# A two-layer model on one core: the feed-forward loop's gate products and the third layer norm moved to other places

### What is the reference?

```
x = x + L0_attn(layernorm(x))     # input product, linear scan over time, output product
x = x + L0_ffn(layernorm(x))      # below
x = x + L1_attn(layernorm(x))     # 16 heads, top-64 of 528 scores, softmax, mixing of heads
x = x + L1_ffn(layernorm(x))      # shared part and 8 experts, top 2

def fp4_quant_dequant(x):         # blocks of 16 along the last axis
    scale = max(max(|xb|) / 6, 1e-12)
    xn = xb / scale
    q = GRID[searchsorted(MID, |xn|)] * sign(xn) * scale      # grid 0 .5 1 1.5 2 3 4 6
L0_ffn: h = silu(q(x) @ q(w_gate).T) * (q(x) @ q(w_up).T);  y = q(h) @ q(w_down).T      # 352 hidden units
layernorm: (x - mean) / sqrt(var + 1e-5)
```

### What was edited?

The loop: `quantise` is cut into `quant_scale` (up to L679), `quant_step` (L682, L684) and `quant_round` (L686 to L690). Between the first two VectorE multiplies tiles 0 and 1 of the next batch, between the second and the third tiles 2 and 3, and the residual add of the batch before comes there too. TensorE makes tiles 2 and 3 of batch b+1, a mix, and tiles 0 and 1 of batch b+2 ahead of the down projection of batch b. The last batch's down projection uses other banks.

The third norm: batch 0's goes through the loop (mean after the second down projection, centring, variance, diagonal and product around the third batch). Keys and scores of head 0 and keys of head 1 come ahead of the last down projection. The other three batches have their means ahead of attention's steps and in step -2 (TensorE's loop over g now begins at -2), squares and centring in step -2, variances in step -1; there one root over all three on ScalarE, and their diagonals are made by GpSimd with three products of 128x512; the wide products (TensorE) and the normed products (VectorE) come at the end of step 0. TensorE waits for them ahead of step 1's work. GpSimd no longer waits for `ln_out`.

```diff
+        diag3 = [turned[:, i, :] for i in (6, 0, 1, 2)]
+        ln3_bank = [bG, bF, bG, bI]
 # TensorE
+            def down(b):
+                banks, out = ((bE, bF, bG), bE) if b < B - 1 else ((bF, bG, bI), bH)
                 pe.wait_ge(sem("hq_ready"), b + 1)
+                if 0 < b < B - 1:
+                    pe.wait_ge(sem("res_ready"), B + b)
                 for k, (o, n) in enumerate(FCH):
+                    if b == 2 and k == 2:
+                        pe.wait_ge(sem("ln_out"), 2 * B + 1)
...
-            pe.wait_ge(sem("ln_out"), 3 * B)
-            for g in range(-4, HEADS + 1):
+            gate_up(0, range(TT))
+            mix(1)
+            gate_up(1, (0, 1))
+            for b in range(B):
+                if b < B - 1:
+                    gate_up(b + 1, (2, 3))
+                if b == 2:
+                    var3(0)
+                if b < B - 1:
+                    mix(1)
+                if b == 2:
+                    wide3(0)
+                if b < B - 2:
+                    gate_up(b + 2, (0, 1))
+                if b == B - 1:
+                    pe.wait_ge(sem("mix_copied"), 10)
+                    pe.wait_ge(sem("ln_out"), 2 * B + 1)
+                    pe.wait_ge(sem("res_ready"), B + b)
+                    keys(0)
+                    pe.wait_ge(sem("h_tok_done"), TT * B)
+                    scores(0)
+                    keys(1)
+                down(b)
+                if b == 1:
+                    mean3(0)
+            mean3(1)
+            mean3(2)
+            for g in range(-2, HEADS + 1):
+                if g == -1:
+                    for b in range(1, B):
+                        var3(b)
+                if g == 1:
+                    pe.wait_ge(sem("ln_out"), 3 * B)
...
+                if g == -2:
+                    mean3(3)
+                if g == 0:
+                    for b in range(1, B):
+                        wide3(b)
 # ScalarE
+            silus(0, range(TT))
+            mix_copy(1)
+            silus(1, (0, 1))
+            for b in range(B):
+                if b < B - 1:
+                    silus(b + 1, (2, 3))
+                if b == 2:
+                    squares(2, (0,))
+                if b < B - 1:
+                    mix_copy(1)
+                if b == 2:
+                    diagonals(2, (0,))
+                if b < B - 2:
+                    silus(b + 2, (0, 1))
+                if b == B - 1:
+                    key_copy(0)
+                hidden_copies(b)
+            for g in range(-2, HEADS + 1):
...
+                if g == -2:
+                    squares(2, range(1, B))
+                if g == -1:
+                    act.wait_ge(sem("ln_inv"), 3 * B)
+                    nc.scalar.activation(rstd[:, TT:], rstd[:, TT:], ACT.Sqrt).then_inc(sem("ln_root"), 1)
 # VectorE
+            hidden(0, range(TT))
+            for b in range(B):
+                h_all, n_all = h_tok[b].rearrange("p t f -> p (t f)"), TT * FI
+                dve.drain()
+                quant_scale(h_all, n_all)
+                if b < B - 1:
+                    hidden(b + 1, (0, 1))
+                if b == 2:
+                    centre3(0)
+                quant_step(h_all, n_all)
+                if b < B - 1:
+                    hidden(b + 1, (2, 3))
                 if b:
                     down_add(b - 1)
+                if b == 2:
+                    deviation(2, 0, ln3_bank[0])
+                quant_round(h_all, n_all).then_inc(sem("hq_ready"), 1)
+                if b == 2:
+                    normed(2, 0, ln3_bank[0])
...
+                if g == -2:
+                    down_add(B - 1)
+                    for b in range(1, B):
+                        centre3(b)
+                if g == -1:
+                    for b in range(1, B):
+                        deviation(2, b, ln3_bank[b])
+                if g == 0:
+                    for b in range(1, B):
+                        normed(2, b, ln3_bank[b])
 # GpSimd
-            pool.wait_ge(sem("ln_out"), 3 * B)
...
+                if g == -1:
+                    pool.wait_ge(sem("ln_root"), 1)
+                    for b in range(1, B):
+                        Gp.tensor_tensor(diag3[b].rearrange("p (t n) -> p t n", t=TT), ident[:, :].unsqueeze(1).broadcast_to((P, TT, P)),
+                                         rstd[:, TT * b:TT * b + TT].unsqueeze(2).broadcast_to((P, TT, P)), ALU.mult).then_inc(sem("ln_diag"), 1)
```

More of the change, by code:

```diff
@@ L309, in _, with gate_up @@
                     mix(1)
-            def gate_up(b):
+            def gate_up(b, tiles):
                 pe.wait_ge(sem("xqT_copied"), b + 1)
-                for t in range(TT):
+                for t in tiles:
                     i = TT * b + t
@@ L318, in gate_up, with mean3 @@
                     mm(quad[2 + i % 2][:, 0:FI], sq[:, b, t * P:t * P + P], guT[:, 1, :], start=True, stop=True).then_inc(sem("gu_done"), 1)
[L320 to L325, removed]
+            def mean3(b):
+                pe.wait_ge(sem("res_ready"), B + b + 1)
+                mm(ln3_bank[b], mean_w[:, :], xr[:, b, :], start=True, stop=True).then_inc(sem("ln_mean"), 1)
@@ new lines, in var3, with wide3 @@
+            def var3(b):
+                pe.wait_ge(sem("ln_sq"), 2 * B + b + 1)
+                for t in range(TT):
+                    last = mm(ln3_bank[b][:, t:t + 1], sq[:, b, t * P:t * P + P], mean_w[:, 0:1], start=True, stop=True)
+                last.then_inc(sem("ln_var"), 1)
+            def wide3(b):
+                pe.wait_ge(sem("ln_diag"), 2 * B + b + 1)
+                mm(ln3_bank[b], ones_w[:, :], diag3[b], start=True, stop=True).then_inc(sem("ln_wide"), 1)
+            def down(b):
+                banks, out = ((bE, bF, bG), bE) if b < B - 1 else ((bF, bG, bI), bH)
@@ L340, in _ @@
-            deviations(2)
-            pe.wait_ge(sem("mix_copied"), 10)
             def keys(g):
@@ L678, in quantise, with quant_step @@
                 dve.drain()
-                V.tensor_tensor(blocks, blocks, rc.unsqueeze(2).broadcast_to((rows, g, QB)), ALU.mult)
+                V.tensor_tensor(blocks, blocks, rc.unsqueeze(2).broadcast_to(whole), ALU.mult)
                 dve.drain()
+            def quant_step(view, n):
+                blocks, mx, rc, e, whole = quant_parts(view, n)
                 V.tensor_scalar(e.bitcast(I32), view.bitcast(I32), 0x7F800000, None, ALU.bitwise_and)
@@ L685, in quantise, with quant_round @@
                 dve.drain()
+            def quant_round(view, n):
+                blocks, mx, rc, e, whole = quant_parts(view, n)
                 V.tensor_tensor(view, view, e, ALU.add)
@@ L689, in quantise @@
                 dve.drain()
-                return V.tensor_tensor(blocks, blocks, mx.unsqueeze(2).broadcast_to((rows, g, QB)), ALU.mult)
+                return V.tensor_tensor(blocks, blocks, mx.unsqueeze(2).broadcast_to(whole), ALU.mult)
+            def quantise(view, n):
+                quant_scale(view, n)
+                quant_step(view, n)
+                return quant_round(view, n)
             V.memset(mean_w[:, :], 1.0 / D)
@@ L746, in down_add, with centre3, hidden @@
                 dve.wait_ge(sem("down_done"), b + 1)
-                V.tensor_tensor(xr[:, b, :], xr[:, b, :], bE[:, :], ALU.add).then_inc(sem("res_ready"), 1)
-            for b in range(B):
-                for t in range(TT):
+                V.tensor_tensor(xr[:, b, :], xr[:, b, :], (bE if b < B - 1 else bH)[:, :], ALU.add).then_inc(sem("res_ready"), 1)
+            def centre3(b):
+                dve.wait_ge(sem("ln_mean"), 2 * B + b + 1)
+                V.tensor_tensor(xc[:, b, :], xr[:, b, :], ln3_bank[b], ALU.subtract).then_inc(sem("ln_xc"), 1)
+            def hidden(b, tiles):
+                for t in tiles:
                     i = TT * b + t
```

66 lines of the change are left out of this document (27 added, 39 removed).

### Where does the old version spend its time?

How to read it: one execution, slowest core, us unless ns; L and a number is a source line. 1 busy time by engine, 2 the same in 40 slices (tenths; PEclk the granted TensorE clock), 3 DMA queues, 4 the chain that set the end, 5 groups by cost and what they waited for, 6 DMA issues and landing times.

```text
span 1108.8 us, 16210 instructions
## 1 busy us (share of the span) xinstructions
PE 958.9 (86%) x4177; PEld 595.4 (54%) x4177; DVE 887.2 (80%) x2862; ACT 746.1 (67%) x1947; POOL 554.5 (50%) x1183
## 2 busy tenths in 40 slices
PE   8749678769999898999998999978989777999998
PEld 4234335426666666666666666655656555533333
DVE  5958687549999998999998999988999994354444
ACT  5022112369999998999998999977999793412221
POOL 5907551026767775767666676754666561000000
PEclk9968889889999999999999999989999998799999
DMA  7000000000000000000000000000000000000000
GB/s 233 1 0 1 0 0 1 1 0 2 1 2 2 2 1 1 1 2 1 2 2 1 2 1 2 2 1 1 2 1 2 1 2 1 1 0 10 9 10 10
DMA packets 5533, 8.81 MB, mean 8 GB/s; under 512 B 1632, under 2 KB 3232, under 8 KB 5280
## 3 DMA queue, kind: packets, MB, share of 16 engines
q1 hardware_dynamic: 5408, 7.51, 2.0%
HBM read 6.46 MB, written 1.05 MB: 7 GB/s over the span
## 4 chain that ended last, share of the span: by engine, by line
DVE 53%; PE 25%; issue 10%; ACT 7%; POOL 2%; DVEq 1%; POOLq 1%; ACTq 1%; DMA 0%
DVE Ex L863 11%; DVE top L814 7%; DVE mixed L808 6%; DVE Sx L777 4%; DVE unread L795 3%; DVE yk L886 2%; PE bA L462 2%; PE bBC L462 2%; DVE away L802 2%; PE bBC L463 2%; PE bH L481 2%; PE bFGI L481 2%; PE bFGI L463 2%; PE bFGI L386 2%; ACT unread L584 1%
## 5 line engine op out<-in xcount | busy, mean ns | idle before, releaser
L1073 POOL TENSOR_TENSOR mixed<-Sx,nthr 128x528 f32<-128x528 f32 (+3 forms) x256 | 185.5, 757 | 11.6 <-issue 11.6
L386 PEld LDWEIGHTS bFGI<-spread,Ex 128*128 128x128 f32 x1280 | 155.1, 199 | 65.4 <-POOL spread L1092 63.3
L400 PE MATMUL bH<-turned 128*128 128x512 f32 (+3 forms) x512 | 153.1, 442 | 36.6 <-ACT turned L611 36.3
L386 PE MATMUL bFGI<-spread,Ex 128*128 128x128 f32 x1280 | 164.9, 286 | 22.1 <-POOL spread L1092 22.0
L584 ACT ACTIVATE unread<-Sx,nthr 128x144 bf16<-128x144 f32 (+3 forms) x256 | 144.0, 564 | 23.8 <-POOL nthr L1054 19.8
L400 PEld LDWEIGHTS bH<-turned 128*128 128x128 f32 x512 | 92.0, 189 | 97.0 <-issue 76.7
L592 ACT ACTIVATE unread<-Sx,nthr 128x144 bf16<-128x144 f32 (+3 forms) x256 | 143.4, 566 | 0.0
L863 DVE SCALAR_TENSOR_TENSOR Ex<-mixed,yk,Ex 128x144 f32<-128x144 f32 (+3 forms) x256 | 139.1, 596 | 1.7 <-ACT Ex L603 1.0
L603 ACT ACTIVATE Ex<-Sx,nmax 128x144 f32<-128x144 f32 (+3 forms) x256 | 125.5, 563 | 0.0
L814 DVE MAX8 top<-mixed 128x8 f32<-128x528 f32 (+3 forms) x256 | 110.8, 493 | 0.0
L1092 POOL TENSOR_TENSOR spread<-ident,rinv 128x512 f32<-128x512 f32 x64 | 66.6, 1041 | 87.5 <-DVE rinv L866 87.5
(11 more groups left out here) (282 smaller groups left out, 1886.7 us busy)
## 6 DMA issues: line engine op xcount, KB each, us to landing
xr<-in_xT SPq DMA_DIRECT2D x4, 256.0 KB, 3.6
w_s<-in_w12T SPq DMA_DIRECT2D x1, 1024.0 KB, 6.4
outT<-xc SPq DMA_DIRECT2D x4, 256.0 KB, 2.0
wq_s<-in_WqT SPq DMA_DIRECT2D x1, 512.0 KB, 3.9
wk_s<-in_WkT SPq DMA_DIRECT2D x1, 512.0 KB, 4.4
wv_s<-in_WvT SPq DMA_DIRECT2D x1, 512.0 KB, 4.3
wo_s<-in_Wo SPq DMA_DIRECT2D x1, 512.0 KB, 4.7
w_s<-in_w3T SPq DMA_DIRECT2D x1, 512.0 KB, 6.9
```

What stands on the lines that cost most here:

```text
L386: last = mm(bFGI[:, k * P:k * P + P], Ex[g % 2][:, t, a:a + P], spread[:, t, :], start=True, stop=True)
L400: last = mm(bH[:, jt * P:T], u[:, jt, :], PT[:, at:at + n], start=h + jt == 0, stop=False)
L1073: Gp.tensor_tensor(y[ph][t], Sx[ph][:, t, 0:NT[t]], nthr[ph][1][:, t:t + 1].broadcast_to((P, NT[t])), ALU.add).then_inc(sem("y_ready"), 1)
```

### How fast was the old version?

| | |
|---|---|
| median of 3 runs | 1109.37 us (1109.3 to 1110.75) |
| the profiled execution | 1110.47 us, its span 1108.8 us |
| busy over the span: PE, DVE, ACT, POOL | 86%, 80%, 67%, 50% |
| mean granted TensorE clock | 0.951 |
| feed-forward loop, from the first gate product to the last residual add begun | 126.1 to 213.7 us |
| first key product of attention | 227.4 us |
| last head's softmax scale (L866) | 927.9 us |

### Did it help?

Faster: a run takes 1.2% less time than it did.

The changed kernel took 1094.26 us, median of four runs (1092.78 to 1097.65), the kernel before 1109.34 beside it. The ratio is 0.9877, with a 95% interval of 0.985 to 0.9905: 13.6 us less (0.0123 of 1109.34). The forecast was 1097.3. The profiled run took 1097.65, with a span of 1095.9 where there were 1108.8.

What follows compares the result with a forecast made beforehand. VectorE was taken to bound the kernel, with slack in the loop and third norm. A 19.4 us lead at the key copy, less 4.7, 1.3 and normed-product costs, left 12.1 gained: 1097.3 us, range 1092 to 1104.5.

Steps and rivals of the forecast that it cites:

- second flip: VectorE's second flip in attention, at 256.40 before: forecast at 244.3, 12.1 us earlier, with the loop unchanged from then on.
- Batches 0 to 2: Feed-forward loop: quantising of these batches forecast to end at 153.7, 170.7 and 186.8, with some contention from GpSimd's products.
- round trips: Loop, between quantising parts: VectorE idles for TensorE's tiles and ScalarE's silus, 3.3 us in batch 0, 1.7 in batch 1.
- normed product's wait: Loop, after batch 2's rounding: VectorE waits some 4 us for batch 0's diagonal and wide product, around 187 to 191.
- add of batch 2: Residual add in batch 3, ahead of rounding: 0.6 us and no wait, with rounding ending at 203.8.
- From there to the key copy: Behind the loop: down projection, means, scores, keys, centring and squares until ScalarE's key copy at 217.7, 19.4 us ahead.
- Root, diagonals, second threshold: Attention's start: ScalarE's root and GpSimd's three diagonals delay head 1's threshold and head 0's pick, 4.7 us paid in full.
- The table load: ScalarE's table switches: 1.28 us each without drain; the skill's rule of about 1.38 more each would give 1100.1.
- other phase in attention: Attention's later heads: GpSimd's shifts meet VectorE's keep steps, 0.67 us more per head, about 1140 us; chance 0.07.
- the change that does nothing too: Loop products wait for the mix every batch, 3.3 us idle each, and added attention work eats the rest: 1109; chance 0.03.
- eaten head start: Moved tiles and norm stand behind longer queues in loop and attention's start, leaving 6 us gained: 1103.3; chance 0.16.
- better rival: Loop and attention's start: full TensorE clock and little contention together, 16 us gained: 1093.4; chance 0.10.

Runs made afterwards that it cites:

- later diagonals: Changed kernel with GpSimd's wait for the root and its three diagonals moved behind head 1's second threshold and head 0's pick; ratio to before 0.9821.
- norm in the old loop: Changed kernel with the loop's engine orders of before, no products between quantising parts, and batch 0's wide and normed products late; ratio to before 0.9967.
- loop alone: Kernel before with quantising in parts and gate tiles in pairs, third norm left whole behind the loop; ratio to before 0.9947.
- early mean: Changed kernel with batch 3's mean directly behind those of batches 1 and 2, ahead of head 1's scores and keys; ratio to before 0.9843.
- filler kernel: Changed kernel with four extra, unread 512-column TensorE products in front of batch 0's wide product; ratio to before 0.986.
- normed product later: Changed kernel with batch 0's diagonal and wide product behind batch 2's copies and down projection, its normed product behind batch 3's step; ratio to before 0.9803.
- three orders: Changed kernel with batch 0's wide and normed products later, GpSimd's three diagonals later, and batch 3's mean early; 1087.32 us, ratio to before 0.9804.

### Why was the prediction right?

The forecast, 12.1 us gained, was 1.5 below what was timed, and 0.8 below the span's 12.9. At the second flip, its last step, 10.9 were there; 2.0 came later, which no step of it has. So the steps hold and most of their sizes do, but that the total came within 0.8 is in part luck: the steps fell 1.2 short by the flip, and the 2.0 behind it, which none of them has, made up for that. Point by point:

- **Batches 0 to 2** ended 1.0, 0.8 and 1.0 early. The step was free of contention (0.89 twice, where I had 2.7 together), for GpSimd's eight 512-wide products now ran while VectorE waited, in 9.44 us for 12.12. Rounding took 5.8 and 5.5 for 6.1 and 6.0. The round trips were about right: 2.60 and 0.66 us of idle time in batch 0 for 3.3, and 1.60 and 0.66 in batch 1 for 1.7.
- **The normed product's wait** was mis-sized: 5.41 for 4.0. 1.0 of it is the earlier end of batch 2, which the wait swallows, for the diagonal doesn't hang on it; the rest is the mix, which ran partly at half clock, 5.45 for 3.8, though from an earlier start. The chain behind it (copy, table load, root, four copies, wide product) took what I had for it. The wide product was put in at half clock, and it ran so. TensorE's timeline of the changed kernel:

```profile
180.28 5.45 PE L243 MATMUL bH<-wo_s,mixed 128*128 128x128 f32 x32
189.08 2.07 PE L334 MATMUL bFGI<-turned,ones_w 128*128 128x512 f32 x2 [3.35 <-ACT turned L561]
...
194.40 4.95 PE L349 MATMUL bE<-turned,wdT 128*128 128x512 f32 x6 [0.68 <-ACT turned L601]
```

- **The add of batch 2**, costed as not waited for, waited 0.81: what stands behind the wide product is the down projection, and at half clock it takes 4.95. I wrote that nobody needs it until 197; it came at 199.4. Rounding so ended at 205.0 for 203.8.
- **From there to the key copy** I was 0.5 short: 219.44 for 217.7, of which 1.2 is the loop's. Inside it two errors nearly cancel. Scores and keys ran on, in part at half clock, until 207.3, 2.3 behind the rounding where 0.3 was forecast; the last down projection ran at full clock, and the means behind it too. (This copy is ScalarE's third, not the second as the list of signs has it.)
- **Root, diagonals, second threshold** were 4.4 for 4.7: GpSimd's threshold starts 14.25 behind the key copy (233.69), where it was 9.81. From key copy to flip the lead fell by 6.8, for 7.3 forecast. The later diagonals gave 3.7 back at head 1, and the rows of the tally (3.17) and of the hits (5.05) show who waited.
- **The table load.** Four loads, at 186.19, 222.27, 229.11 and 236.64, each 1.28 us, with the next instruction within 0.02 (229.11 and 1.28, then 230.41). By the Trainium skill (ScalarE: Activation LUTs, What ACT_TABLE_LOAD costs) another 1.38 of drain belongs to each; by that rule the trace disagrees, and the time is not the 1100.1 that it would give.
- **Rivals.** The other phase in attention is out (850.4 for 852.4), the change that does nothing too. The eaten head start is right in one thing, a late diagonal by a slow mix, but the tiles had the room I gave them. The early batches went as the better rival has them, and the half clock kept the rest from following.
- **The first mechanism**, the loop's round trips, was worth less alone than expected (6.7 for 8.5), the norm in the old loop far less (1.2 for 9.7). My sum never needed the split, and would have been wrong on it.

Still open are the last 2.0 us, and why the clock falls during the mix. Of the 2.0, 0.5 lie between the flip and head 1's reciprocal, 1.0 in the two jumps, 0.5 in the output. The loop alone has neither jump (10.43 and 15.48 us for these two steps from head to head, 10.44 and 15.49 before), and every kernel with the norm moved has both jumps (10.08 or 10.09, 14.83 or 14.84), so they come with the norm; how is not shown. The rest is within what profiles differ by: from head 1's reciprocal to the end the loop alone took 839.1, the early mean 837.7, the changed kernel 841.5 and before 843.1.

As to the clock, in the changed kernel it fell with TensorE busy, in the filler kernel, with the same instructions up to that point, it didn't. Stretches with length, busy time of TensorE's matmuls and weight loads, VectorE, ScalarE and GpSimd, clock, DMA share, GB/s; the changed kernel's, then the filler kernel's:

```profile
168.00:180.00 12.00, 9.30 (x38) 5.22 (x36) 11.34 (x14) 3.86 (x8) 4.07 (x5) 1.00 0.00 1
...
180.00:183.00 3.00, 3.00 (x22) 3.00 (x22) 2.45 (x5) 0.00 (x0) 0.00 (x0) 0.77 0.00 0
...
195.00:198.00 3.00, 3.00 (x5) 1.04 (x4) 2.84 (x3) 0.00 (x0) 0.00 (x0) 0.50 0.00 0
```

```profile
169.00:181.00 12.00, 9.58 (x35) 5.16 (x33) 11.26 (x14) 3.71 (x8) 4.98 (x5) 1.00 0.00 1
...
183.00:186.00 3.00, 3.00 (x27) 2.82 (x26) 2.92 (x2) 0.00 (x0) 0.00 (x0) 1.00 0.00 0
```

Over the nine profiles in which TensorE has this order of work there, the mix took 3.82 where it began at 182.17 or later (three), and 5.44 or 5.45 where it began at 181.44 or earlier (six), whatever the kernel: the normed product later and the three orders do the same up to there and fell on either side. The fall is from the upper level of 2.4 GHz (1.00 in the rows) to the lower of 1.2 GHz (0.50). No run varied the start by itself.

### What carries over to other kernels?

Where engines run in order, put a consumer behind the longest chain that feeds it and not where its data's batch ends: the same three instructions one batch step later were worth 6.6 us. Read a wait's price together with what is queued behind the waiting instruction on its own engine, for the add paid as well. And split a change by undoing one part in the whole, too: parts tried alone (6.7 and 1.2) said little of the sum (18.1 with the same place for batch 0's products).

### What did the runs show of the hardware?

VectorE's two-input step over 1408 columns took 1.63 alone, 1.88 beside GpSimd's 256-wide products and 2.30 beside the 512-wide ones. What is added is a fixed piece for each instruction and doesn't grow with its length: beside the 512-wide products a step over 512 columns took 1.37 for 0.69 ahead of the loop, and the one-input step (L682) 1.57 for 0.89, each 0.67 or 0.68 more, as the long one is. It costs both: eight 256-wide products took 4.67 beside a reduce and 8.81 beside rounding. Not all eight are slowed. Five took 0.62 or a hundredth less, as those beside the reduce, and three 2.00, one beside each of the three rounding steps, as if one product waited out most of a VectorE step. GpSimd's timeline in the changed kernel, the eight as one row, then one of the three:

```profile
134.30 9.44 POOL L1126 TENSOR_TENSOR mixed<-wo_s,post_s 128x512 f32<-128x512 f32 x8 [12.96 <-PE bH L239]
...
163.26 8.81 POOL L1130 TENSOR_TENSOR mixed<-mv_s,post_s 128x256 f32<-128x256 f32 x8 [7.80 <-PE bH L241]
...
166.38 2.00 POOL L1130 TENSOR_TENSOR mixed<-mv_s,post_s 128x256 f32<-128x256 f32 x1
```

The start-up up to the loop differed by 3.8 us between profiles of kernels with the same code there, while the end of rounding and head 1, counted from the loop's start, repeated to 0.02 in the two profiles of the changed kernel.
